# Second graph layer of a graph-attention and feed-forward kernel: its terms by feature blocks and earlier, its units by destination halves, and the last 1/z spread by TensorE

## The chip, the cores and the metric

The kernel runs on one core of one Trainium2 chip. The metric is the device time of one execution in microseconds (us), as the median of several. All data are float32 except where said.

## The reference, cut to what matters

Two graph-attention (GAT) layers over 1250 nodes and 41250 edges (loops included), then a soft mixture of 64 feed-forward experts. Only the border between the two GAT layers is touched.

```
def gat_layer(x, W, a_src, a_dst, bias, src, dst, heads, out_c, concat):
    h = (x @ W).reshape(n, heads, out_c)
    al_s = einsum('nhc,hc->nh', h, a_src);  al_d = einsum('nhc,hc->nh', h, a_dst)
    e = leaky_relu(al_s[src] + al_d[dst], 0.2)
    m = segment_max(e, dst);  ex = exp(e - m[dst]);  z = segment_sum(ex, dst)
    alpha = ex / (z[dst] + 1e-16)
    out = segment_sum(h[src] * alpha[:, :, None], dst)        # + bias
h   = elu(gat_layer(layernorm(x), W1, ..., heads=8, out_c=96, concat=True))
out = gat_layer(h, W2, ..., heads=1, out_c=768, concat=False)
x   = x + out;   x = x + experts(layernorm(x))
```

## The kernel before

The 1250 nodes are 10 tiles (NT) of 125 (NP). Edges are a dense count matrix, source by destination (CNT3).

**First layer.** It is done in 16 blocks (NBLK): block b is head b % 8 on destination half b // 8. A block has 10 units, one per source tile. A unit is four operations in a pipeline: ScalarE `upper` (a Relu), GpSimd `add` (adds a row spread over all partitions), ScalarE `exponential` into PSUM (`XB`, two buffers), VectorE `weighted` (times the counts, into `PR`, three buffers), and TensorE `gather`, which accumulates 97 rows by 626 destinations into `OUTB` (row 0 is the sum z). Each float32 matmul stands as two records in the trace, so a unit's gather is x4. After a block ScalarE's `sums_out` takes `OUTB` out, and only then can the next block's gather begin. 1/z then goes a long way: TensorE turns z into columns (`turn_z`), VectorE takes the reciprocal (`columns`), TensorE turns it back (`turn_rows`), VectorE copies it out (`row_out`), the sync engine (SP) writes it to memory and reads it back spread over 112 partitions (`spread_rows`), GpSimd multiplies (`scaled`). ScalarE's `below`, two operations, and VectorE's `elu` follow, and SP moves the block's 96 rows to their place in `O1T`, features by nodes (`regroup`). The first destination half of `O1T`, tiles 0 to 4, is full after block 7; the second, tiles 5 to 9, after block 15.

In block b, GpSimd does `scaled(b - 2)` after its third add (k == 2), ScalarE does `sums_out(b - 1)` at k == 1 and `below(b - 2)` at k == 5, VectorE `elu(b - 2)` at k == 8. `running_max` of later blocks keeps VectorE busy up to block 12; in blocks 14 and 15 there is none.

**Second layer.** `terms2` gives the two attention terms of a node tile: 6 matmuls of 2 columns (one per 128 features, KD = 6) into PSUM bank 0. Tiles 0 to 4 are done inside blocks 14 and 15 (k in 1, 4, 7), tiles 5 to 9 after block 15 and after two tiles of projection. ScalarE takes them out (`terms2_out`). `project` makes h @ W2, tile by tile, in two halves of 384 columns (12 records each) that alternate between PSUM banks 6 and 7; ScalarE's `projected` stores each half, and a bank's next half waits for that. From the terms two rows are made and spread through memory: al_d (`row2_out(0)`, `ADB2`), and the shift (`row2_out(1)`, `RB2`), which needs `running_max2` over all 10 tiles, ten transposes (L1482) and four small VectorE operations. Then come 20 units (NUNIT2) as in a block, each on one source tile and one destination half; unit n is tile n // 2, half n % 2. ScalarE does them between the stores of the projection. `gather2` sums them: 10 destination tiles of 20 matmuls, of which the first waits for every unit and every stored half. VectorE's `finish2(i)` adds x, which is loaded anew (`X2`, over the place of `O1T`) and to which GpSimd first adds the bias, ten tiles in a row (L555). `gather2(2)` waits for `finish2(0)`, since they share PSUM banks.

**The queue of SP** is one order written out by hand. Its tail: rows of the second layer, then a wait for all of the second layer's units (`p_ready`), the loads of ln_g, ln_b and the first expert bias (L446, L447), a wait for the last projection (`h2_psum`), the load of x (L450), the load of phi (L451). Then, once `gather2` is over, the expert weights, 384 loads of 1.5 MB in a ring of three buffers.

```
446:                sp.dma_start(v, a).then_inc(par_in, 16)
449:            for a, b in ((0, 112), (112, NP)):
450:                sp.dma_start(X2[a:b, :, 0:D], x.rearrange("(t p) d -> p t d", p=NP)[a:b, :, :]).then_inc(x_again, 16)
```

## Time and profile before

| | us |
|---|---|
| median of 3 runs (lowest to highest) | 2429.97 (2429.24 to 2432.37) |
| the profiled execution | 2434.23 |
| its span in the profile | 2431.9 |
| last gather of block 15 ends | 572.5 |
| last projection ends | 668.0 |
| first gather2 starts | 668.8 |
| last gather2 ends, expert weights start to load | 806.0 |

The profile page divides the span into engines and lines; times inside it count from the span's start. PE is TensorE, PEld its weight loads, DVE VectorE, ACT ScalarE, POOL GpSimd. TensorE's clock has two levels, 2.4 GHz (1.00 in the rows) and 1.2 GHz (0.50). The execution that was profiled is 4.3 us longer than the median of the runs.

### The profile page before, as it was taken

To read this page: it belongs to the slowest core of one execution; us is meant where nothing else is said; L and a number is where in the kernel's file an instruction comes from. 1 tells how busy PE (TensorE), PEld (TensorE's weight loads), DVE (VectorE), ACT (ScalarE), POOL (GpSimd) and SP (SyncE) were. 2 spreads that over 40 slices of the span, in tenths; PEclk is the share of its full clock that TensorE was granted. 3 is DMA by queue.
4 is the path that set the end of the run, shared out by engine and by line. 5 is a ranking of instruction groups with operands and counts; after the bars stand their busy time and mean duration, and the time that the engine had idled before them with its cause. 6 is when DMAs were issued, how large, how long until landed. Compare 5 with 4: busy or idle time off the path is not lost.

```text
span 2431.9 us, 22068 instructions
## 1 busy us (share of the span) xinstructions
PE 1781.8 (73%) x9066; PEld 797.7 (33%) x9066; DVE 808.0 (33%) x1357; ACT 496.3 (20%) x705; POOL 332.8 (14%) x263
## 2 busy tenths in 40 slices
PE   5994777779999888776676666676666776765666
PEld 4652443446565444222122122122222222221122
DVE  6998999974324222110110011011111111100102
ACT  1222888883511112010010010010010010000000
POOL 1122677772420000000000000000000000000000
PEclk8997888888999998888889888988898888877987
DMA  5001211111140300699999999999999999999997
GB/s 160 1 1 30 77 54 49 52 58 41 30 115 1 156 0 1 256 425 425 425 424 425 425 425 425 425 422 425 425 411 425 425 415 425 425 414 425 425 424 295
DMA packets 125188, 649.65 MB, mean 267 GB/s; under 512 B 9832, under 2 KB 12916, under 8 KB 125087
## 3 DMA queue, kind: packets, MB, share of 16 engines
q1 hardware_dynamic: 123431, 645.87, 65.5%
q10 hardware_dynamic: 1656, 2.37, 0.4%
q8 instruction: 72, 1.18, 0.2%
q14 instruction: 29, 0.24, 0.0%
HBM read 640.37 MB, written 3.98 MB: 265 GB/s over the span
## 4 chain that ended last, share of the span: by engine, by line
DMA 46%; PE 29%; DVE 6%; ACT 4%; issue 3%; SPq 1%; POOL 1%; DVEq 0%; ACTq 0%
DMA arena<-in_L_ffn_w_dram 45%; PE ps L1687 6%; PE ps L1500 5%; PE ps L1655 5%; PE ps L1550 5%; PE ps L1411 2%; PE ps L1462 2%; DVE arena L1037 1%; ACT ps L657 1%; DVE ps L996 1%; SPq L470 1%; ACT arena L648 1%; DMA arena<-row_dram 1%; PE ps L1578 1%; PE ps L1615 1%
## 5 line engine op out<-in xcount | busy, mean ns | idle before, releaser
L1655 PE MATMUL ps<-arena 128*32 128x512 f32 x2304 | 342.8, 740 | 231.9 <-DMA arena<-in_L_ffn_w_dram 229.8
L1687 PE MATMUL ps<-arena 128*32 128x384 f32 x3072 | 354.4, 617 | 194.8 <-DMA arena<-in_L_ffn_w_dram 194.8
L1411 PE MATMUL ps<-arena 125*97 125x313 f32 x640 | 229.8, 507 | 56.6 <-DVE arena L1037 52.7
L1265 DVE SCALAR_TENSOR_TENSOR arena<-ps,arena 125x384 f32<-125x384 f32 x160 | 98.9, 618 | 507.7 <-PE ps L1615 505.5
L1687 PEld LDWEIGHTS ps<-arena 128*32 128x32 f32 x3072 | 107.9, 132 | 425.9 <-DMA arena<-in_L_ffn_w_dram 246.8
L529 POOL TENSOR_TENSOR arena<-arena 125x626 f32<-125x626 f32 x160 | 221.3, 1407 | 63.9 <-ACT arena L648 46.0
L1655 PEld LDWEIGHTS ps<-arena 128*32 128x32 f32 x2304 | 76.9, 127 | 451.0 <-DMA arena<-in_L_ffn_w_dram 261.4
L571 POOL COPY arena<-arena 128x384 f32<-128x384 f32 x14 | 8.3, 622 | 1177.2 <-PE ps L1655 1050.5
L1210 DVE RECIPROCAL arena<-ps 128x1 f32<-128x1 f32 x8 | 1.3, 168 | 505.5 <-PE ps L1578 505.5
L1411 PEld LDWEIGHTS ps<-arena 125*97 125x97 f32 x640 | 114.4, 192 | 156.8 <-DVE arena L1037 64.5
L657 ACT ACTIVATE ps<-arena 125x626 f32<-125x626 f32 x160 | 124.6, 779 | 75.6 <-DVE arena L1037 56.9
L1037 DVE SCALAR_TENSOR_TENSOR arena<-ps,arena 125x626 f32<-125x626 f32 x160 | 128.2, 803 | 28.7 <-ACT ps L657 28.7
L1500 PE MATMUL ps<-arena 125*125 125x384 f32 (+1 forms) x400 | 130.4, 486 | 0.8 <-ACT arena L680 0.8
L648 ACT ACTIVATE arena<-arena 125x626 f32<-125x626 f32 x160 | 128.2, 803 | 5.8 <-DMA arena<-al_dram 5.8
L1578 PE MATMUL ps<-arena 125*128 125x384 f32 (+1 forms) x320 | 126.1, 521 | 2.6 <-DVE arena L1192 2.6
L1615 PE MATMUL ps<-arena 128*125 128x384 f32 x320 | 125.4, 519 | 1.1 <-issue 1.1
L799 ACT ACTIVATE arena<-arena 128x1 f32<-128x1 f32 x8 | 1.6, 203 | 572.1 <-DVE arena L1218 572.1
L996 DVE SCALAR_TENSOR_TENSOR ps<-arena,ps 125x626 f32<-125x626 bf16 x128 | 111.1, 868 | 2.2
L1550 PE MATMUL ps<-arena 128*125 128x512 f32 x240 | 111.7, 625 | 0.0
L1357 PE MATMUL ps<-arena 128*125 128x392 f32 x240 | 88.9, 507 | 10.9 <-ACT arena L607 10.9
L1500 PEld LDWEIGHTS ps<-arena 125*125 125x125 f32 x400 | 74.3, 187 | 54.3 <-ACT arena L680 1.4
L921 DVE TENSOR_SCALAR arena<-arena 125x400 f16<-125x400 f16 x320 | 87.0, 344 | 14.7 <-PE ps L1328 14.6
(222 smaller groups left out, 1535.4 us busy)
## 6 DMA issues: line engine op xcount, KB each, us to landing
arena<-in_L_ffn_w_dram SPq DMA_DIRECT2D x384, 1536.0 KB, 15.9
arena<-in_x_dram SPq DMA_DIRECT2D x2, 3360.0 KB
arena<-al_dram SPq DMA_DIRECT2D x16, 313.0 KB, 4.0
arena<-row_dram SPq DMA_DIRECT2D x16, 312.5 KB, 3.8
arena<-row_dram SPq DMA_DIRECT2D x16, 273.4 KB, 4.4
out_dram<-arena SPq DMA_DIRECT2D x5, 672.0 KB
arena<-in_L_ffn_phi_dram SPq DMA_DIRECT2D x1, 3072.0 KB, 29.0
arena<-in_L_gnn_W_dram ACTq DMA_DIRECT2D x6, 384.0 KB, 10.8
```

The lines of the kernel that those rows point to most:

```text
L529: g.tensor_tensor(RL[u % 4], RL[u % 4], R2B[b % 3][0:NP, :], ALU.add).then_inc(summed, 1)
L648: a.activation(RL[u % 4], ADB[b % 2][0:NP, :], ACT.Relu, scale=1 - SLOPE, bias=ALSU[:, k, h:h + 1]).then_inc(upper_ready, 1)
L657: a.activation(XB[u % 2], two(RL[u % 4]), ACT.Exp, bias=ALSL[:, k, h:h + 1]).then_inc(e_ready, 1)
L996: v.scalar_tensor_tensor(out=MAXB, in0=edges, scalar=al, in1=MAXB, op0=ALU.add, op1=ALU.max).then_inc(max_step, 1)
L1037: v.scalar_tensor_tensor(out=two(PR[u % 3]), in0=XB[u % 2], scalar=1.0, in1=two(CNT3[:, k, base:base + HSP]), op0=ALU.min, op1=ALU.mult).t ...
L1411: last = m.matmul(OUTB[:, f, :], H1[:, k, b % HEADS, :], PR[u % 3][:, HS2 * f:HS2 * f + HS2], start=(k == 0), stop=(k == NT - 1))
L1500: last = m.matmul(ps[0:NP, 4 + 2 * s + f, 0:HALF + f], P2[k][:, NP * i:NP * i + NP], H2[:, k, f * HALF:f * HALF + HALF + f], start=(k == 0 ...
L1550: last = m.matmul(ps[0:NP, 2 + 2 * (i % 2) + f, :], XCT[i % 2][:, k, :], PHT[:, k, 512 * f:512 * f + 512], start=(k == 0), stop=(k == KD - 1))
L1578: last = m.matmul(ps[:, b + f, 0:HALF + f], DC[:, k, :], X2[:, k, f * HALF:f * HALF + HALF + f], start=(k == 0), stop=(k == NT - 1))
L1615: m.matmul(ps[0:NP, 5 + q % NPB, 0:HALF], CTC[:, NP * i:NP * i + NP], YS[e % 4][:, f * HALF:f * HALF + HALF], start=True, stop=True).then_ ...
L1655: last = m.matmul(ps[32 * q:32 * q + 32, j, :], XGS[:, k, q, PSLOT * b:PSLOT * b + 32], RG[slot][:, q, 512 * j:512 * j + 512], start=(u == ...
L1687: last = m.matmul(ps[32 * q:32 * q + 32, 3 + f, 0:HALF], HTS[:, 2 * k + j, q, PSLOT * b:PSLOT * b + 32], RG[slot][:, q, D * j + HALF * f:D ...
```

## The change

Six things are changed together.

1. `terms2` of tiles 0 to 4 moves from blocks 14 and 15 to block 13 (k = 7, 8, 9) and block 14 (k = 0, 1); ScalarE's `terms2_out(0)` from block 15, k = 8, to block 14, k = 3.
2. `terms2` of tiles 5 to 9 runs by feature blocks: blocks 0 to 3 for all five tiles as soon as block 13 is regrouped, block 4 after block 14's, block 5 after block 15's. Only one half tile of projection stands between them, where two whole tiles stood ahead of all. The order of halves on ScalarE follows.
3. In blocks 14 and 15 `scaled(b - 2)` moves from k == 2 to k == 5, `below` from k == 5 to k == 8, `elu` from k == 8 to k == 9.
4. 1/z of block 15 no longer goes through memory: TensorE spreads z over 97 partitions by a matmul with a row of ones (`spread_z`, 2 matmuls of 313 columns), VectorE takes the reciprocal of all 97 x 626 and multiplies. One round of `spread_rows` falls away.
5. The 20 units go by destination halves (626, then 624 destinations): first all ten tiles of the first half, then of the second. ScalarE puts one store of the projection between them at a time.
6. `gather2` takes both column halves of a source tile in turn; its first destination tile waits unit by unit for the first half, the second for all. It begins on PSUM banks 6 and 7, and the transposes of the parameters (`turn_params`) follow `gather2(1)`, where they followed `gather2(0)`. The memset of `H2`'s ones moves ahead of the units on GpSimd.

The semaphores of three start-up steps are merged, and a row of ones is set there. SP's tail stands as it was.

```diff
@@ sync engine
-            for b in range(NBLK + 1):
+            for b in range(NBLK):
                 spread_rows(b + 2)
...
+            regroup(NBLK - 2)
             regroup(NBLK - 1)
@@ GpSimd
-                    if k == 2 and b >= 2:
+                    if k == (2 if b < NBLK - 2 else HT) and b >= 2:
                         scaled(b - 2)
             scaled(NBLK - 2)
-            scaled(NBLK - 1)
@@ ScalarE
-                    if k == 5 and b >= 2:
+                    if k == (5 if b < NBLK - 2 else NT - 2) and b >= 2:
                         below(b - 2)
-                    if k == NT - 2 and b == NBLK - 1:
+                    if k == 3 and b == NBLK - 2:
                         terms2_out(0)
...
             for n in range(NUNIT2):
                 if n + 2 < NUNIT2:
                     upper2(n + 2)
                 exponential2(n)
-                if n % 5 == 4:
-                    projected(5 + n // 5)
+                while out < 7 + (2 * NT - 7) * (n + 1) // (NUNIT2 - 1):
+                    projected(out)
+                    out += 1
@@ VectorE
-            columns(NBLK + 2)
-            row_out(NBLK + 2)
+            dve.wait_ge(zb_psum, 1)
+            c.step(v.reciprocal(two(RZB[(NBLK - 1) % 2][0:HC + 1, :]), ZB))
+            v.scalar_tensor_tensor(out=OR[(NBLK - 1) % 3], in0=OR[(NBLK - 1) % 3], scalar=1.0, in1=RZB[(NBLK - 1) % 2][0:HC + 1, :],
+                                   op0=ALU.mult, op1=ALU.mult).then_inc(last_scaled, 1)
             elu(NBLK - 2)
@@ TensorE
+            def spread_z():
+                pe.wait_ge(o_ready, NBLK)
+                pe.wait_ge(p_ready, NUNIT)
+                for f in range(2):
+                    last = m.matmul(ZB[:, f, :], ONER, OR[(NBLK - 1) % 3][0:1, HS2 * f:HS2 * f + HS2], start=True, stop=True)
+                last.then_inc(zb_psum, 1)
...
-            turn_z(NBLK - 1)
-            turn_rows(NBLK + 2)
+            spread_z()
+            late = range(HT, NT)
+            regrouped(NBLK - 3)
+            terms2(late, range(4))
             project(0)
+            regrouped(NBLK - 2)
+            terms2(late, (4,))
+            regrouped(NBLK - 1)
+            terms2(late, (5,)).then_inc(al2_psum, 1)
             project(1)
-            regrouped(1)
-            terms2(range(HT, NT))
...
-            pe.wait_ge(p_ready, NUNIT + NUNIT2)
...
+                if i == 1:
+                    pe.wait_ge(p_ready, NUNIT + NUNIT2)
+                for k in range(NT):
+                    if i == 0:
+                        pe.wait_ge(p_ready, NUNIT + k + 1)
+                    for f in range(2):
```

The order of instructions shows three places. In the rows of TensorE a gather is two matmuls `97x313`, `125x2` is `terms2` (6 for a tile), `125x384` a matmul of `project` (6 for a half), `10x125` turns rows, `125x1` turns z, `125x125` are the transposes of the maxima.

On TensorE, from the turned rows of block 13 on, before:

```order
L1417 MATMUL ps<-arena 10x125
L1411 MATMUL ps<-arena 97x313 x10
L1426 MATMUL ps<-arena 125x2 x6
L1411 MATMUL ps<-arena 97x313 x6
L1401 MATMUL ps<-arena 125x1 x5
L1426 MATMUL ps<-arena 125x2 x6
L1411 MATMUL ps<-arena 97x313 x4
L1417 MATMUL ps<-arena 10x125
```

The same place now:

```order
L1425 MATMUL ps<-arena 10x125
L1419 MATMUL ps<-arena 97x313 x2
L1442 MATMUL ps<-arena 125x2 x6
L1419 MATMUL ps<-arena 97x313 x2
L1442 MATMUL ps<-arena 125x2 x6
L1419 MATMUL ps<-arena 97x313 x2
L1442 MATMUL ps<-arena 125x2 x6
L1419 MATMUL ps<-arena 97x313 x2
L1442 MATMUL ps<-arena 125x2 x6
L1419 MATMUL ps<-arena 97x313 x2
L1442 MATMUL ps<-arena 125x2 x6
L1419 MATMUL ps<-arena 97x313 x6
```

Five gathers, three of block 13 and two of block 14, followed one another, and tiles of terms stood after the fifth and the eighth (and in three more places up to the end); now a tile stands after each of these five gathers, and none in what follows.

On TensorE, from the last gathers of block 15 to the second turned row of the second layer, before:

```order
L1411 MATMUL ps<-arena 97x313 x6
L1401 MATMUL ps<-arena 125x1 x5
L1417 MATMUL ps<-arena 10x125
L1462 MATMUL ps<-arena 125x384 x24
L1426 MATMUL ps<-arena 125x2 x30
L1469 MATMUL ps<-arena 10x125
L1462 MATMUL ps<-arena 125x384 x12
L1482 MATMUL ps<-arena 125x125 x10
L1462 MATMUL ps<-arena 125x384 x6
L1469 MATMUL ps<-arena 10x125
```

The same place now (L1435, `97x313 x2`, is `spread_z`):

```order
L1419 MATMUL ps<-arena 97x313 x6
L1435 MATMUL ps<-arena 97x313 x2
L1442 MATMUL ps<-arena 125x2 x20
L1459 MATMUL ps<-arena 125x384 x6
L1442 MATMUL ps<-arena 125x2 x10
L1459 MATMUL ps<-arena 125x384 x6
L1464 MATMUL ps<-arena 10x125
L1459 MATMUL ps<-arena 125x384 x6
L1502 MATMUL ps<-arena 125x125 x10
L1459 MATMUL ps<-arena 125x384 x6
L1464 MATMUL ps<-arena 10x125
L1459 MATMUL ps<-arena 125x384 x96
```

Four halves of the projection stood ahead of all terms; one half stands among them now.

On ScalarE, the end of the second layer's units, before (L680 stores a half of the projection, L722 and L729 are a unit's two operations, L749 belongs to the parameters):

```order
L729 ACTIVATE ps<-arena 125x2x313 [waits p_ready,summed]
L722 ACTIVATE arena<-arena 125x626 [waits e_ready]
L729 ACTIVATE ps<-arena 125x2x313 [waits p_ready,summed]
L722 ACTIVATE arena<-arena 125x626 [waits e_ready]
L729 ACTIVATE ps<-arena 125x2x313 [waits p_ready,summed] x3
L680 ACTIVATE arena<-ps 125x384 [waits h2_psum] x4
L749 COPY arena<-ps 128x384 [waits par_psum]
```

The same place now (L687 stores a half, L729 and L736 are a unit's two operations):

```order
L729 ACTIVATE arena<-arena 125x624 [waits e_ready]
L736 ACTIVATE ps<-arena 125x2x312 [waits p_ready,summed]
L687 ACTIVATE arena<-ps 125x384 [waits h2_psum]
L736 ACTIVATE ps<-arena 125x2x312 [waits p_ready,summed]
L687 ACTIVATE arena<-ps 125x384 [waits h2_psum]
L736 ACTIVATE ps<-arena 125x2x312 [waits p_ready,summed]
L757 COPY arena<-ps 128x384 [waits par_psum]
```

The last four stores stood behind all units; now the last unit stands behind the last store.

## Rows read from the trace of the kernel before

**Rows 1.** The page's chain that ended last, shares of the span by line.

```profile
DMA arena<-in_L_ffn_w_dram 45%; PE ps L1687 6%; PE ps L1500 5%; PE ps L1655 5%; PE ps L1550 5%; PE ps L1411 2%; PE ps L1462 2%; DVE arena L1037 1%; ACT ps L657 1%; DVE ps L996 1%; SPq L470 1%; ACT arena L648 1%; DMA arena<-row_dram 1%; PE ps L1578 1%; PE ps L1615 1%
```

**Rows 2.** Timeline of TensorE: start, length, instructions [idle before <- what ended it].

```profile
527.77 3.70 PE L1411 MATMUL ps<-arena 125*97 125x313 f32 x12 [0.45 <-DVE arena L1037]
...
539.21 4.49 PE L1411 MATMUL ps<-arena 125*97 125x313 f32 x8 [2.08 <-DVE arena L1037]
...
557.32 2.35 PE L1411 MATMUL ps<-arena 125*97 125x313 f32 x8 [0.96 <-ACT arena L664]
559.51 1.37 PE L1426 MATMUL ps<-arena 128*125 128x2 f32 x12
...
574.61 17.34 PE L1462 MATMUL ps<-arena 128*125 128x384 f32 x48
591.79 8.64 PE L1426 MATMUL ps<-arena 128*125 128x2 f32 x60
...
600.86 10.61 PE L1462 MATMUL ps<-arena 128*125 128x384 f32 x24
```

**Rows 3.** Timeline of GpSimd: the multiply by 1/z of blocks 12, 13 and 14.

```profile
534.73 1.30 POOL L535 TENSOR_TENSOR arena<-arena 97x626 f32<-97x626 f32 x1 [4.03 <-DMA arena<-row_dram]
...
557.06 1.29 POOL L535 TENSOR_TENSOR arena<-arena 97x626 f32<-97x626 f32 x1 [6.62 <-DMA arena<-row_dram]
...
573.78 1.29 POOL L535 TENSOR_TENSOR arena<-arena 97x626 f32<-97x626 f32 x1 [5.09 <-DMA arena<-row_dram]
```

**Rows 4.** Stretches: length, busy of PE, PEld, DVE, ACT, POOL, PEclk, DMA share, GB/s.

```profile
540.00:545.00 5.00, 5.00 (x15) 2.92 (x13) 2.31 (x4) 4.97 (x8) 4.39 (x5) 0.50 0.00 0
...
594.00:596.00 2.00, 2.00 (x21) 2.00 (x20) 0.00 (x0) 0.00 (x0) 0.00 (x0) 1.00 0.00 0
596.00:598.00 2.00, 2.00 (x12) 2.00 (x12) 0.00 (x0) 0.00 (x0) 0.00 (x0) 0.52 0.00 0
```

**Rows 5.** Timeline of ScalarE: the two operations of a unit, the last store of the projection.

```profile
562.00 0.80 ACT L648 ACTIVATE arena<-arena 125x626 f32<-125x626 f32 x1
562.71 0.77 ACT L657 ACTIVATE ps<-arena 125x626 f32<-125x626 f32 x1
...
668.00 0.49 ACT L680 ACTIVATE arena<-ps 125x384 f32<-125x384 f32 x1 [3.38 <-PE ps L1462]
```

**Rows 6.** Timeline of VectorE: two reciprocals, between them the second half of `running_max2`.

```profile
574.25 0.19 DVE L1016 RECIPROCAL arena<-ps 125x5 f32<-125x5 f32 x1 [3.07 <-PE ps L1401]
...
600.95 7.74 DVE L1086 SCALAR_TENSOR_TENSOR arena<-arena 125x1250 f32<-125x1250 bf16 x5
...
772.06 0.75 DVE L1133 RECIPROCAL arena<-arena 128x96 f32<-128x96 f32 x1 [0.35 <-ACT arena L761]
```

**Rows 7.** Issue to landing: line L413 (regrouping); first expert bias, us last.

```profile
DMA to landing us min/median/max: 2.5/2.7/3.4
...
arena<-in_L_ffn_b_dram SPq DMA_DIRECT2D x1, 384.0 KB, 5.1
```

**Rows 8.** Timeline of SP: the first and last load of parameters, and x.

```profile
659.34 0.50 SPq L446 DMA_DIRECT2D arena<-in_L_ffn_ln_g_dram  x1
...
660.53 1.32 SPq L447 DMA_DIRECT2D arena<-in_L_ffn_b_dram  x1
668.00 0.96 SPq L450 DMA_DIRECT2D arena<-in_x_dram  x2
```

**Rows 9.** GpSimd, VectorE and TensorE at the start of gather2: timelines.

```profile
690.55 16.39 POOL L555 TENSOR_TENSOR arena<-arena 125x768 f32<-125x768 f32 x10 [21.88 <-DMA arena<-in_x_dram]
...
692.20 0.16 DVE L1114 TENSOR_SCALAR arena<-ps 125x1 f32<-125x1 f32 x1 [32.89 <-POOL arena L555]
...
694.83 0.21 DVE L1121 BATCH_NORM_AGGREGATE arena<-arena 125x2 f32<-125x12 f32 x1
...
668.77 13.16 PE L1500 MATMUL ps<-arena 125*125 125x384 f32 x40 [0.81 <-ACT arena L680]
...
684.19 26.11 PE L1500 MATMUL ps<-arena 125*125 125x384 f32 x80
```

More of the change, by code:

```diff
@@ L57 @@
 NBLK = 2 * HEADS
-NCONST = 3 + 1
+NCONST = 3 + 2
 NUNIT = NBLK * NT
@@ L68 @@
 NPB = 3
+SPLIT2 = ((0, HSP), (HSP, NODES - HSP))
 class Chain:
@@ L703, in _ @@
             below(NBLK - 2)
+            below(NBLK - 1)
             projected(0)
-            below(NBLK - 1)
+            terms2_out(1)
             projected(1)
-            terms2_out(1)
             def row2_out(q):
@@ L737, in _ @@
             upper2(1)
-            projected(4)
+            for n in range(4, 7):
+                projected(n)
+            out = 7
             for n in range(NUNIT2):
@@ L742, in _ @@
                 exponential2(n)
-                if n % 5 == 4:
-                    projected(5 + n // 5)
-            for i in range(9, NT):
-                projected(i)
+                while out < 7 + (2 * NT - 7) * (n + 1) // (NUNIT2 - 1):
+                    projected(out)
+                    out += 1
             act.wait_ge(par_psum, 1)
@@ L1095, in _ @@
                     running_max2(HT * n + k)
-                if n == 0:
-                    elu(NBLK - 1)
+                    if n == 0 and k == 0:
+                        elu(NBLK - 1)
             dve.wait_ge(max2T_psum, 1)
@@ L1138, in _ @@
             for i in range(NT):
-                finish2(i, i % 2)
+                finish2(i, (i + 1) % 2)
                 if 2 <= i < 2 + ST // 2:
@@ L1421, in _, with terms2, regrouped, project @@
                 turn_rows(b)
-            def terms2(tiles):
-                for i in tiles:
-                    for k in range(KD):
-                        last = m.matmul(ps[0:NP, 0, 2 * i:2 * i + 2], O1T[:, k, NP * i:NP * i + NP], W2C[:, k, :], start=(k == 0), stop=(k == KD - 1))
-                    if i % HT == HT - 1:
-                        last.then_inc(al2_psum, 1)
-            def regrouped(n):
-                for r in range(2):
-                    pe.wait_ge(o1T_in[r], 16 * REGROUPED[r][HEADS // 2 * (n + 1)])
+            def spread_z():
[4 more added lines that the diff above has]
+                last.then_inc(zb_psum, 1)
+            def terms2(tiles, blocks):
+                for k in blocks:
+                    for i in tiles:
+                        last = m.matmul(ps[0:NP, 0, 2 * i:2 * i + 2], O1T[:, k, NP * i:NP * i + NP], W2C[:, k, :], start=(k == 0 and i == tiles[0]), stop=(k == KD - 1),
+                                        skip_group_check=True)
+                return last
+            def regrouped(b):
+                for r in range(2):
+                    pe.wait_ge(o1T_in[r], 16 * REGROUPED[r][(b - r) // 2 + 1])
+            def project(n):
+                i, f = n // 2, n % 2
+                if n < 2:
+                    pe.wait_ge(o_ready, NBLK)
+                else:
+                    pe.wait_ge(h2_stored, n - 1)
+                for k in range(KD):
+                    last = m.matmul(ps[0:NP, 6 + f, 0:HALF], O1T[:, k, NP * i:NP * i + NP], W2A[:, k, f, 0:HALF], start=(k == 0), stop=(k == KD - 1), skip_group_check=True)
+                last.then_inc(h2_psum, 1)
+            def turn_rows2(q, v):
+                m.transpose(ROWP2[q], v, IDENT[0:NP, 0:NP]).then_inc(row2_psum, 1)
             for b in range(NBLK):
@@ L1483, in _ @@
             last.then_inc(max2T_psum, 1)
-            project(3, (0,))
+            project(3)
             pe.wait_ge(cols2_ready, 1)
             turn_rows2(1, COLS2)
-            project(3, (1,))
-            for i in range(4, NT):
-                project(i)
+            for n in range(4, 2 * NT):
+                project(n)
             pe.wait_ge(h2_stored, 2 * NT)
             pe.wait_ge(h2_ones, 1)
-            pe.wait_ge(p_ready, NUNIT + NUNIT2)
             def gather2(i, s):
@@ L1525, in _ @@
             for i in range(NT):
-                gather2(i, i % 2)
-                if i == 0:
+                gather2(i, (i + 1) % 2)
+                if i == 1:
                     turn_params()
```

96 lines of the change are left out of this document (44 added, 52 removed).

## The prediction

> **What bounds the kernel now.** I read the page's chain first, then the timelines of the engines from 527 to 700, then the DMA queue of SP. Almost half of the chain is the expert weights [rows 1]. They start to load when `gather2` is over, at 806.0, and whatever brings that moment forward or back should reach the end one to one. Ahead of it the limit changes three times.
>
> In blocks 14 and 15 GpSimd stands still for 4.03 and 6.62 us at `scaled`, because 1/z of the block has not come back from memory [rows 3], and its adds for all later units wait behind. At the first of these TensorE runs dry for 2.08 us, and then its clock is low: two gathers take 4.49 us from 539.2, where they take 2.35 at 557.3 [rows 2]; the whole stretch from 540 to 545 is at 0.50 with TensorE busy throughout [rows 4].
>
> From the last gather (T0 = 572.5) to `gather2` (668.8) TensorE is the limit, 96.3 us. A half tile of projection takes 3.87 us at the full clock: 3.38 of waiting and 0.49 of storing on ScalarE, which only follows [rows 5]. The 30 matmuls of the late terms take 8.64 us; 12 records take about 1.2 in the blocks [rows 2], 60 would take 6. Within them the clock falls from 1.00 to 0.52 [rows 4], and the two halves behind them take 10.61 rather than 7.74 [rows 2]. GpSimd's and VectorE's units are done 9 us before the last projection, as the load of the parameters, which waits for them, shows (659.3 against 668.0) [rows 8].
>
> From 668.8 on TensorE is the limit again, but only just. x is ordered when the last projection ends, 668.0 [rows 8], lands at 690.55, the first add of b2 takes till 692.20, and `finish2(0)` till 695.04. `gather2(2)`, which needs that, could start at 684.26 + 12.92 = 697.2, where `gather2(1)` ends: the two are one row of x80 without a gap [rows 9]. So x has 2.15 us to spare.
>
> **Part A: blocks 13 to 15.** From 527.77 TensorE has five gathers at 1.1 and now five tiles of terms at 1.2 between them [rows 2], so it is busy up to 539.5. ScalarE comes to `terms2_out(0)` after the unit k = 3 of block 14, at about 537.4, and waits for the fifth tile until 539.5: a new wait, with the units behind it. From there a unit costs ScalarE its two operations, 1.42 us [rows 5], GpSimd about as much. `scaled(12)` now comes after the sixth add, at 536 or later, and its row is there at 534.7 [rows 3]: no stall; for `scaled(13)` the same. Block 14 then ends with 5.9 units from 543.1, `below` (two operations, 1.5) ahead of the last: 551.8, and `sums_out` lets block 15 begin at 553.6, where it began at 557.3 [rows 2]. Block 15 is ten units at 1.42, with `below` again ahead of the last: 14.2 where it took 15.2. T0 comes 4.7 sooner at the full clock. TensorE idles some 2 us at each end of a block, which before was enough for the low clock; block 15 can catch up most of that, as gathers take 1.1 of 1.42. I take -4.0. Bounds: -5 with nothing lost, +3 if the slow stretch from 538 to 551, which held gathers and terms mixed, comes again with 10 us of terms and gathers mixed one to one.
>
> **Part B: from T0 to gather2.** Counted from T0. `sums_out` and `spread_z` (4 records of 313 columns, as a gather, 1.1): to 2.2. `elu(13)` now comes after the last `weighted`, its second piece is ordered at 0.3 and lands up to 3.4 later at worst, 2.7 as a rule [rows 7]: terms may start near 3.4. 40 records: 4.1 at the full clock, 7 at the low one. The half tile `project(0)`: 3.9, or 6.7 at the low clock, 10.61 - 3.87 [rows 2].
>
> On VectorE the reciprocal is new. 5 columns take 0.19 and 96 take 0.75 [rows 6], so 6.1 ns a column and 4.0 us for 626. With the multiply and `below`, `elu(14)` ends at 7.9 and `elu(15)` near 10.3, where it ended at 14.6; its rows land at 13.4. Terms of blocks 4 and 5 are over at 14.4 (full clock) or 18.5 (low). The Trainium skill, "VectorE: DVE Perf Modes", section "Walkthrough: the 8-slice pipeline in each mode", has Reciprocal as an iterative divide with a repeat count of 8. At 0.96 GHz that makes 5.2 us (an estimate from that page), 1.2 more than the rows give, and the sum 1.2 higher at most.
>
> Then `project(1)`, the turned row, `project(2)`. `running_max2` of tiles 5 to 9 needs 0.4 + 7.74 [rows 6] after 16.4, when VectorE is free of the first five, so 24.5: at the full clock TensorE waits 2.0 for it, at the low clock not at all. Transposes 1.1, 17 more halves 65.8, stores and start 0.8. Sum: 92.3 at the full clock throughout, 94.9 with the low clock from 2 to 15. TensorE has done little from T0 - 2 on, idles twice, then does terms: the low clock is the nearer case. I take 94.6, that is -1.7 against 96.3; bounds -4 and +1. The sum is the same work as before; what is saved is mostly the low clock after the terms and the 1.0 less of waiting for z.
>
> The units do not set the end of this part: 20 x 1.42 of ScalarE and 13 stores between them are 35 us in a window of 50. But ScalarE now has the last unit behind the last store.
>
> **Part C: what was queued behind the units.** SP's tail is unchanged: parameters wait for all units, x waits for the parameters' orders. Before, that was past 9 us ahead of the last projection. Now the last unit's exponential comes 0.4 after the last projection's end E, the exponential and `weighted` take 0.8 each: E + 2.0. Then 2.5 us of issue (659.34 to 661.85) [rows 8]: x is ordered at E + 4.55, not at E. The parameters are in flight too: the last of them lands 5.1 after its order [rows 7], 3.7 after x's order. How much that delays x lies between 0 and 3.7; I take 1.5, since they are a sixth of the bytes of x and phi. So x lands 6.05 later against `gather2`'s start, 2.15 was spare, and TensorE stands still for 3.9 us ahead of `gather2(2)`. After an idle of 2.08 the clock was low for long [rows 2]; at the low clock a `gather2` loses up to 1.7 in its first 3.5 us. Together +5.6. Bounds: 0, if x loads so much faster that the shift is hidden, and +9, with 3.7 and a full clock loss.
>
> The Trainium skill, "DMA: Bandwidth & Descriptors", section "Queues, rings and completion order", says that on each DMA engine descriptors are consumed in ring order. By that x starts only when the parameters' descriptors are through, the stall becomes 6.1, and the sum 2.2 higher, 2432.2.
>
> **At nothing:** the memsets and merged semaphores at the start (GpSimd waits there for the edges anyway), the alternating halves in `gather2` (the gathers of the first layer alternate banks too, 313 columns at 1.1 per four), the transposes of the parameters one place later (same 2.3 us, and the phi transposes wait for phi, which lands some 10 us before they need it).
>
> **Sum.** -4.0 - 1.7 + 5.6 = -0.1 on the profiled execution's 2434.2 (span 2431.9), which lies 4.3 above the median of 2429.97. The difference carries over: 2429.9, rounded to 2430.
>
> **Rivals.**
> 1. The load of x is no limit. Its 22.5 us in the rows are long for 3.75 MB; if it takes 18 with the start moved, the wait of part C is gone and the front's gain stands: -5.7, 2424. Against it: nothing in the change makes the load faster. With a gain in front at its best end the same.
> 2. Slower: the low clock takes hold in block 13 or 14, where terms (which let the clock fall within 5 us at 596) now alternate with gathers for 12 us, and keeps TensorE the limit to the end of block 15. It decides from the point where the slow stretch is longer than the 13 us of before: +3 rather than -4, with part C 2437.
> 3. The change does not do what it says in front: the wait of ScalarE at `terms2_out(0)` and the late `below` take back what the stalls gave, T0 moves by 1 only, and part C stands: 2433; with ring order 2435.
>
> **Chances.** The forecast, everything within 0.2% (4.9 us, about what a measurement of this kernel tells from no change), with the mild forms of all rivals: 0.57. Rival 1 in full: 0.23. Rivals 2 and 3 with the late x: 0.20. So faster 0.23, same 0.57, slower 0.20. The range takes in rival 1 and most of rival 2: 2423 to 2437.
>
> **What would show it.** A: no idle of more than 1 us at `scaled` in blocks 14 and 15, the last gather of block 15 ending near 568.5, PEclk 1.00 from 530 to 550. B: `gather2` starting 94 to 95 us after it, a reciprocal of 4 us, TensorE without idle after the transposes. C: the load of x ordered 4.5 us after the last projection, and an idle of about 4 us ahead of the third `gather2`, released by VectorE and behind it x. The prediction is wrong if that idle is missing, or if the slow clock lasts through block 15.

## The result, and the profile after

| | median us (lowest to highest) | runs |
|---|---|---|
| before | 2431.17 (2425.30 to 2434.61) | 20 |
| after | 2435.78 (2431.95 to 2446.00) | 20 |

The changed kernel is slower: ratio 1.0026, with a 95% interval of 1.0017 to 1.0035. The forecast was no change, 2430. The time lies inside the range of 2423 to 2437, but a change was measured where none was forecast: the interval is all above 1, and its middle is past the 0.2% within which the forecast had put the time. The profiled execution took 2435.9, its span is 2433.9, against 2434.2 and 2431.9 before.

The same three stretches are compared here as in the prediction: from the first gather after the turned rows of block 13 to the end of the last gather (T0), from T0 to the first `gather2`, and `gather2` itself.

| us | before | after | forecast of the difference | found |
|---|---|---|---|---|
| first gather after the turn of block 13 | 527.8 | 529.8 | | +2.0 (ahead of the change) |
| from there to T0 (part A) | 44.8 | 44.4 | -4.0 | -0.3 |
| T0 to the first `gather2` (part B) | 96.2 | 94.5 | -1.7 | -1.8 |
| `gather2`, all ten (part C) | 137.2 | 142.5 | +5.6 | +5.3 |
| from there to the end of the span | 1625.9 | 1622.7 | none | -3.2 |

Parts B and C came as forecast in this trace, part A did not. (One trace has its own chance in part A, as the experiments show.) The 2.0 us at the start and the -3.2 at the end are not put down to the change. At 242 us the two traces were within 0.4 of each other; over all fourteen traces of this document the stretch starts between 526.2 and 530.4, and what follows `gather2` takes 1622.0 to 1627.2, neither in an order that follows the edits. So the span of one trace can't give the price of a part; the ratios of many executions do, and the three stretches show where it arises.

**Part A.** The timeline of TensorE after the change, in the columns of [rows 2]:

```profile
529.82 1.30 PE L1419 MATMUL ps<-arena 125*97 125x313 f32 x4 [0.45 <-DVE arena L1045]
530.96 1.37 PE L1442 MATMUL ps<-arena 128*125 128x2 f32 x12
532.18 1.27 PE L1419 MATMUL ps<-arena 125*97 125x313 f32 x4
...
537.11 2.38 PE L1419 MATMUL ps<-arena 125*97 125x313 f32 x4
539.29 2.52 PE L1442 MATMUL ps<-arena 128*125 128x2 f32 x12
541.67 2.38 PE L1419 MATMUL ps<-arena 125*97 125x313 f32 x4
...
546.23 5.37 PE L1419 MATMUL ps<-arena 125*97 125x313 f32 x12
...
560.18 7.20 PE L1419 MATMUL ps<-arena 125*97 125x313 f32 x20 [1.49 <-DVE arena L1045]
```

A gather and a tile of terms together take 2.36 us at first (529.82 to 532.18) and 4.56 from 537.11 on (to 541.67). There is no idle time between them: the idle time of 2.08 in [rows 2] is gone, as forecast, but the clock is low all the same. The stretches say it of the clock itself (length, PE busy, PEclk, DMA share, GB/s):

```profile
530.00:535.00 5.00, 5.00 (x34) 1.00 0.48 111
535.00:540.00 5.00, 5.00 (x25) 0.66 0.40 123
540.00:545.00 5.00, 5.00 (x20) 0.50 0.02 3
545.00:550.00 5.00, 5.00 (x15) 0.50 0.00 0
550.00:555.00 5.00, 5.00 (x23) 0.97 0.00 0
```

TensorE counts as busy throughout and is granted 1.2 GHz nevertheless, from about 537 to 550. The level rises again within the three gathers that follow the last tile. ScalarE waits for the fifth tile 6.90 us, where 2.1 was forecast:

```profile
546.40 0.18 ACT L692 ACTIVATE arena<-ps 125x10 f32<-125x10 f32 x1 [6.90 <-PE ps L1442]
```

On GpSimd the multiplies by 1/z stand without an idle time, where [rows 3] has 4.03 and 6.62 us. In their place stands an idle time behind ScalarE:

```profile
540.38 1.29 POOL L540 TENSOR_TENSOR arena<-arena 97x626 f32<-97x626 f32 x1
547.37 7.03 POOL L534 TENSOR_TENSOR arena<-arena 125x626 f32<-125x626 f32 x5 [5.70 <-ACT arena L652]
...
563.80 1.30 POOL L540 TENSOR_TENSOR arena<-arena 97x626 f32<-97x626 f32 x1
```

**Part B.** TensorE from T0 on:

```profile
575.22 1.29 PE L1435 MATMUL ps<-arena 1*97 1x313 f32 x4 [0.96 <-ACT arena L668]
577.05 8.04 PE L1442 MATMUL ps<-arena 128*125 128x2 f32 x40 [0.54 <-DMA arena<-arena]
584.96 5.53 PE L1459 MATMUL ps<-arena 128*125 128x384 f32 x12
590.32 2.24 PE L1442 MATMUL ps<-arena 128*125 128x2 f32 x20
...
600.88 1.35 PE L1502 MATMUL ps<-arena 125*125 125x125 f32 x10 [0.36 <-DVE arena L1096]
...
606.06 62.11 PE L1459 MATMUL ps<-arena 128*125 128x384 f32 x192
```

The 40 records of the late terms take 8.04 us, near the 7 that were given to the low clock, and the wait ahead of the transposes is 0.36. VectorE's reciprocal over 97 rows is 4.07 us long, against 4.0 from [rows 6] and 5.2 from the estimate by the Trainium skill, "VectorE: DVE Perf Modes", "Walkthrough: the 8-slice pipeline in each mode"; the trace decides for the rows:

```profile
576.55 4.07 DVE L1083 RECIPROCAL arena<-ps 97x626 f32<-97x626 f32 x1 [2.87 <-PE ps L1435]
```

**Part C.** SP's queue, for [rows 8]:

```profile
670.24 0.50 SPq L450 DMA_DIRECT2D arena<-in_L_ffn_ln_g_dram  x1
...
672.06 1.30 SPq L454 DMA_DIRECT2D arena<-in_x_dram  x2
```

and TensorE, for [rows 9]:

```profile
668.75 26.15 PE L1522 MATMUL ps<-arena 125*125 125x384 f32 x80 [0.58 <-ACT arena L687]
...
700.54 14.84 PE L1522 MATMUL ps<-arena 125*125 125x384 f32 x40 [3.31 <-DVE arena L1129]
```

GpSimd shows when x has landed:

```profile
695.99 16.39 POOL L559 TENSOR_TENSOR arena<-arena 125x768 f32<-125x768 f32 x10 [32.75 <-DMA arena<-in_x_dram]
```

The parameters go out 2.1 us after the last projection (668.2), x 3.9 after it, and x lands 23.9 after its order (22.5 before). TensorE stands still for 3.31 us ahead of the third `gather2`, which then takes 14.84, where each of the two in the row of x80 takes 13.1. In the page's chain the load of x now has a share that it did not have in [rows 1]:

```profile
DMA arena<-in_L_ffn_w_dram 47%; PE ps L1709 5%; PE ps L1677 5%; PE ps L1572 5%; PE ps L1522 4%; PE ps L1459 3%; PE ps L1419 2%; ACT ps L661 1%; DVE arena L1045 1%; DVE ps L1004 1%; ACT arena L652 1%; DMA arena<-in_x_dram 1%; SPq L474 1%; DMA arena<-row_dram 1%; PE ps L1442 1%
```

### The profile page after: what moved, and what is told of

It is laid out like the page before. It is cut to its first block, busy times and chain, and to the rows that moved or that the text cites. A ratio compares the mean times of both kernels' runs of the same rounds, so it can differ in the third digit from the quotient of the medians.

```text
span 2433.9 us, 22050 instructions
## 1 busy us (share of the span) xinstructions
PE 1780.0 (73%) x9064; PEld 798.1 (33%) x9064; DVE 814.3 (33%) x1357; ACT 495.2 (20%) x705; POOL 332.8 (14%) x263
## 4 chain that ended last, share of the span: by engine, by line
DMA 49%; PE 26%; DVE 6%; ACT 3%; issue 3%; SPq 1%; POOL 1%; DVEq 0%; ACTq 0%; POOLq 0%
DMA arena<-in_L_ffn_w_dram 47%; PE ps L1709 5%; PE ps L1677 5%; PE ps L1572 5%; PE ps L1522 4%; PE ps L1459 3%; PE ps L1419 2%; ACT ps L661 1%; DVE arena L1045 1%; DVE ps L1004 1%; ACT arena L652 1%; DMA arena<-in_x_dram 1%; SPq L474 1%; DMA arena<-row_dram 1%; PE ps L1442 1%
```

## The experiments

Two theories stood after the traces. The first: the terms of the first tiles, crowded between gathers, bring TensorE's clock down and cost what part A should gain. The second: the late load of x alone makes the loss. They exclude each other only if one of them is the whole of it. Each ratio below is to the kernel before, timed in turn with it on the same chip, with its 95% interval. (The medians of before in the four groups were 2431.17, 2429.72, 2429.67 and 2430.18. A ratio need not equal the quotient of two medians; the two differ by up to 0.1% here.)

**x loaded ahead of the parameters** (the changed kernel; undoes part C alone).

```diff
@@ sync engine
+            sp.wait_ge(h2_psum, 2 * NT)
+            for a, b in ((0, 112), (112, NP)):
+                sp.dma_start(X2[a:b, :, 0:D], ...).then_inc(x_again, 16)
             sp.wait_ge(p_ready, NUNIT + NUNIT2)
             for v, a in zip(LDP, (ln_g, ln_b)):
                 sp.dma_start(v, a).then_inc(par_in, 16)
             sp.dma_start(LDB, fb1).then_inc(par_in, 16)
-            sp.wait_ge(h2_psum, 2 * NT)
-            for a, b in ((0, 112), (112, NP)):
-                sp.dma_start(X2[a:b, :, 0:D], ...).then_inc(x_again, 16)
```

> The changed kernel with one thing else: the load of x stands ahead of the parameters' loads and of the wait for the units, so it is ordered when the last projection ends. Theory late x (the third gather2 waits 3.3 us for x and then runs 1.7 us longer at the low clock): both go, 5 us less than the changed kernel, about 1 to 2 us above or below the kernel before. Rival expert weights (the loss lies in how the experts' loads fall, not in x): no change against the changed kernel, the idle goes but the time stays.

Measured: 2429.48, ratio 1.0004 (0.9990 to 1.0018). Against the changed kernel's 1.0026 that is 0.22% back, and the idle time ahead of the third `gather2` is gone. TensorE in this kernel:

```profile
664.96 26.15 PE L1522 MATMUL ps<-arena 125*125 125x384 f32 x80 [0.58 <-ACT arena L687]
...
693.37 13.21 PE L1522 MATMUL ps<-arena 125*125 125x384 f32 x40
```

`gather2` as a whole takes 137.5 us again. What follows from this: part C is a loss and has about the size that it was given. It is not the whole, since what is left is no faster than before, although parts A and B were to gain 5.7.

**The early terms back in their places**, with their fetch (the changed kernel; undoes item 1 of the change).

```diff
@@ ScalarE
-                    if k == 3 and b == NBLK - 2:
+                    if k == NT - 2 and b == NBLK - 1:
                         terms2_out(0)
@@ TensorE
-                    n = NT * (b - NBLK + 3) + k - HT - 2
+                    n = 3 * (b - NBLK + 2) + k // 3 if b >= NBLK - 2 and k in (1, 4, 7) else -1
```

> The changed kernel with the terms of tiles 0 to 4 back in blocks 14 and 15 (k = 1, 4, 7) and their output at block 15, k = 8. Theory mixed terms (terms and gathers one to one let the clock fall at 537, and that eats what the missing stalls give): clock at 1.00 through block 14, last gather some 4 us earlier, 4 us less than the changed kernel. Rival low clock anyway (the clock falls in blocks 13 to 15 wherever the terms stand, since TensorE idles between units): the last gather moves by less than 1 us and the time stays.

Measured: 2428.98, ratio 0.9993 (0.9981 to 1.0004). Here stood the larger surprise, in the trace: part A's stretch is 37.5 us, 7.3 less than before, where the forecast for the whole of part A had been 4.0. The clock of TensorE in it:

```profile
535.00:540.00 5.00, 5.00 (x28) 1.00 0.32 94
540.00:545.00 5.00, 5.00 (x27) 0.85 0.02 3
545.00:550.00 5.00, 5.00 (x25) 0.81 0.17 45
550.00:555.00 5.00, 4.04 (x21) 1.00 0.19 60
```

**Both edits together.**

> Both edits together on the changed kernel. Theories late x and mixed terms add up: 9 us less than the changed kernel, some 5 less than the kernel before. If only late x holds: 5 less than the changed kernel, level with the one before.

Measured: 2422.96, ratio 0.9971 (0.9961 to 0.9981). The two losses add up, so both theories hold, each for its part. This kernel beats both: by the ratios 7 us less than before and 13 less than the changed one.

**x late, in the kernel before** (part C alone).

```diff
@@ sync engine
             sp.wait_ge(p_ready, NUNIT + NUNIT2)
+            sp.wait_ge(h2_stored, 2 * NT)
             for v, a in zip(LDP, (ln_g, ln_b)):
                 sp.dma_start(v, a).then_inc(par_in, 16)
             sp.dma_start(LDB, fb1).then_inc(par_in, 16)
+            sp.wait_ge(par_in, 48)
             sp.wait_ge(h2_psum, 2 * NT)
```

> The kernel before, with the load of x ordered late alone: the parameters wait for the last store of the projection, and x waits until they have landed, some 6.7 us after the last projection. Theory late x: x lands at about 28.5 us after the first gather2's start rather than 21.8, TensorE idles 4.6 us ahead of the third gather2 and loses up to 1.7 us by the clock: 5 to 6 us more than the kernel before. Rival expert weights: the idle appears, the time moves by less than 2 us.

Measured: 2435.16, ratio 1.0018 (1.0007 to 1.0028). The whole loss of part C can be had without the rest of the change. This edit delays the order of x by more than the change did, 6.5 us after the last projection (665.94) instead of 3.9, but with the parameters landed x lands at nearly the same distance from it: 28.2 us, against 27.8 in the changed kernel. Its trace shows x ordered at 672.40, the same idle time, and the same slow `gather2` behind it:

```profile
698.67 14.88 PE L1502 MATMUL ps<-arena 125*125 125x384 f32 x40 [3.33 <-DVE arena L1123]
```

**The late scalings alone**, in the kernel before (item 3 of the change, half of part A).

```diff
@@ GpSimd
-                    if k == 2 and b >= 2:
+                    if k == (2 if b < NBLK - 2 else HT) and b >= 2:
                         scaled(b - 2)
@@ ScalarE
-                    if k == 5 and b >= 2:
+                    if k == (5 if b < NBLK - 2 else NT - 2) and b >= 2:
                         below(b - 2)
@@ VectorE
-                    if k == NT - 2 and b >= 2:
+                    if k == (NT - 2 if b < NBLK - 2 else NT - 1) and b >= 2:
                         elu(b - 2)
```

> The kernel before with one edit: in blocks 14 and 15 the scaling on POOL, the activation `below` on ACT and the elu on VectorE behind it come later in their block, as in the change (part A, the half that takes POOL's stalls away). Nothing else of the change. In the run that undid the early terms (terms_back) the stretch from the turn of block 13 to the end of the last gather took 37.5 us, against 44.8 before and 44.4 in the changed kernel. If this edit alone is what shortened it, this kernel is about 7 us faster than before: 2424, ratio 0.997, with no idle time of 2 us on PE around 539 and the granted clock at 1.00 in most of 535 to 550. If only my forecast's 4 us is right for it, 2427. If it needs the rest of the change, 2431, no difference.

Measured: 2424.42, ratio 0.9969 (0.9959 to 0.9979), part A's stretch again 37.5 us. TensorE's timeline, against the 2.08 idle and 4.49 busy of [rows 2]:

```profile
536.04 1.37 PE L1426 MATMUL ps<-arena 128*125 128x2 f32 x12
537.27 3.39 PE L1411 MATMUL ps<-arena 125*97 125x313 f32 x12
...
542.54 4.02 PE L1411 MATMUL ps<-arena 125*97 125x313 f32 x8
```

Three edited lines are worth all that the best version gains. (0.31% is 7.5 us; the medians of this group are 5.3 apart.)

**The early terms alone**, in the kernel before (item 1).

```diff
@@ ScalarE
-                    if k == NT - 2 and b == NBLK - 1:
+                    if k == 3 and b == NBLK - 2:
                         terms2_out(0)
@@ TensorE
-                    if b >= NBLK - 2 and k in (1, 4, 7):
-                        i = 3 * (b - NBLK + 2) + k // 3
+                    i = NT * (b - NBLK + 3) + k - HT - 2
+                    if 0 <= i < HT:
                         if i == 0:
```

> The kernel before with one edit: the terms of the first five tiles behind five gathers in a row from block 13's gather 7 on, and their fetch on ACT in block 14, as in the change; the scalings stay where they were. If the early terms cost 7 us by themselves, whatever else stands there, 2438, ratio 1.003. If they cost what they do because they bring the clock to its low level, and the kernel before was at it in block 14 anyway (0.50 in 540 to 550) for its idle time of 2 us, the two share one stretch: 2431 to 2434, ratio 1.000 to 1.001.

Measured: 2431.32, ratio 1.0008 (0.9997 to 1.0020), part A's stretch 45.8 us against 44.8. Without the late scalings the early terms cost little, because the kernel before loses a stretch at the low clock in block 14 in any case. The prices of the two edits don't add up one by one: the crowded terms cost their full price only once the stalls are gone.

**Part A alone**, both edits above in the kernel before.

> The kernel before with the whole of part A of the prediction (early terms on PE with their early fetch, late scalings) and nothing of parts B and C. The prediction gave it 4.0 us: 2426 to 2427, ratio 0.998. By the runs so far the early terms give back what the late scalings gain (-0.31% by themselves), where they stand behind five gathers in a row: 2430 to 2432, ratio 0.9995 to 1.0005, the stretch from the turn of block 13 to the end of the last gather about 42 to 45 us, with the clock at 0.50 in a stretch of 5 to 15 us of it.

Measured: 2434.23, ratio 1.0018 (1.0006 to 1.0029): worse than I had expected after the runs before it. In its trace the clock fell by the second gather and stayed low through all that followed:

```profile
526.34 1.30 PE L1411 MATMUL ps<-arena 125*97 125x313 f32 x4 [0.45 <-DVE arena L1037]
527.47 1.37 PE L1426 MATMUL ps<-arena 128*125 128x2 f32 x12
528.70 2.21 PE L1411 MATMUL ps<-arena 125*97 125x313 f32 x4
530.70 2.52 PE L1426 MATMUL ps<-arena 128*125 128x2 f32 x12
```

Part A's stretch was 48.5 us here. The trace of the changed kernel, with 44.4, had caught a late fall, at about 537.

**The fetch late** (the changed kernel; ScalarE's `terms2_out(0)` back in block 15, the terms still early). This separates the clock from ScalarE's wait of 6.9 us.

```diff
@@ ScalarE
-                    if k == 3 and b == NBLK - 2:
+                    if k == NT - 2 and b == NBLK - 1:
                         terms2_out(0)
```

> The changed kernel with one edit: ACT fetches the first five tiles' sums in block 15 instead of block 14, so its wait of 6.9 us, and POOL's idle 5.7 us behind it, go; the early terms on PE stay. Theory 1, the clock: PE had no idle time between 530 and 557, ran at the low level from 537 to 550, and will do so again; only the 1.5 to 1.9 us in which PE then waits for units (557.4 and 560.2) are gained, perhaps with the dip of the clock behind them: 2432 to 2434, ratio to the kernel before 1.0005 to 1.001, and the clock at 0.50 in 540 to 545. Theory 2, the fetch: ACT's wait is what cost the gain: 2429, ratio 0.999.

Measured: 2435.54, ratio 1.0028 (1.0016 to 1.0040), no better than the changed kernel. The theory of the fetch falls, and so does the small gain that I had expected under the other one. ScalarE's wait was only a picture of TensorE's slowness; with the fetch gone it waits at another place, 7.3 us at `sums_out`:

```profile
540.97 0.87 ACT L668 ACTIVATE arena<-ps,arena 97x626 f32<-97x626 f32 x1 [7.32 <-PE ps L1419]
```

In this trace the clock was low for all five pairs:

```profile
531.61 2.52 PE L1442 MATMUL ps<-arena 128*125 128x2 f32 x12
533.99 2.38 PE L1419 MATMUL ps<-arena 125*97 125x313 f32 x4
536.17 2.52 PE L1442 MATMUL ps<-arena 128*125 128x2 f32 x12
...
552.23 6.21 PE L1419 MATMUL ps<-arena 125*97 125x313 f32 x12
```

It had fallen in the gather ahead of the first tile, so here the crowded terms did not bring the low level; it lasted through all of them.

**The early terms spread out** (the changed kernel; the first tile again behind block 13's gather 7, but three or four gathers from one tile to the next).

```diff
@@ TensorE
-                    n = NT * (b - NBLK + 3) + k - HT - 2
+                    n = {(13, 7): 0, (14, 1): 1, (14, 4): 2, (14, 7): 3, (15, 1): 4}.get((b, k), -1)
```

and the fetch late, as above.

> The changed kernel with the first terms as early as in the change (the first behind block 13's gather 7), but behind every third gather, in block 13 (7), 14 (1, 4, 7) and 15 (1), and fetched in block 15. Theory 1, the clock falls because two-column products stand behind each of five gathers in a row: spread so, it does not, and the stretch is as short as with the terms back in their place: 2429, ratio 0.999. Theory 2, it is the early place: no better than the changed kernel with the late fetch, 2433 to 2436, ratio 1.001 to 1.002.

Measured: 2430.51, ratio 1.0008 (0.9997 to 1.0019), against 1.0028 (1.0016 to 1.0040) with the terms crowded and all else the same; the two intervals just touch. The stretch is 36.4 us instead of 50.0, with the clock at 1.00 in every slice from 530 to 560, of which these are three:

```profile
535.00:540.00 5.00, 5.00 (x29) 1.00 0.00 0
540.00:545.00 5.00, 5.00 (x31) 1.00 0.01 3
545.00:550.00 5.00, 4.04 (x24) 1.00 0.37 105
```

The early moment of the first tile alone does not bring the loss, then. But the test doesn't part crowding from moment for the rest: four of the five tiles now stand at the very places of before (block 14, k = 1, 4, 7, and block 15, k = 1), and only one stands early. That the crowding costs the time rests on the traces, where pairs of gather and tile run at the low level; five crowded tiles at another moment were not tried. Whether spread early terms are as good as terms in their old place (0.9993) this pair leaves open; the intervals overlap.

**Part B alone** (the changed kernel without its parts A and C).

> The changed kernel without part A (terms of the first tiles and scalings at the places of before) and without part C (x loaded ahead of the parameters): what is left is the 1/z by PE, the late terms by blocks, and the units by destination halves. The prediction gave it 1.7 us between the last gather and the first gather of the second layer: ratio 0.9993, 2429.5. If nothing of it reaches the end, 1.000. An interval of a tenth of a per cent can hardly part these two by the total; the stretch between the two gathers can, in the trace: 94.5 us against 96.2 in the kernel before.

Measured: 2428.54, ratio 0.9993 (0.9983 to 1.0003), just the ratio of the forecast; but the interval takes in 1. In the trace the stretch from T0 to `gather2` is 93.9 us. The reciprocal took 4.07 again.

**The units' end earlier** (the changed kernel; ScalarE does the last four stores behind all units).

```diff
@@ ScalarE
-                while out < 7 + (2 * NT - 7) * (n + 1) // (NUNIT2 - 1):
+                while out < 7 + (2 * NT - 11) * (n + 1) // (NUNIT2 - 1):
                     projected(out)
                     out += 1
+            for n in range(out, 2 * NT):
+                projected(n)
```

> The changed kernel with one edit: ACT keeps the last four stores behind all units, so the units end some us before the last projection, and the parameters, which wait for the units, are out before it; x stays behind the parameters in SP's order. If x is late because its order waits behind the parameters' wait and orders (part C), x is ordered within 1 us of the last projection, the idle time of 3.3 us ahead of the third gather of the second layer shrinks below 1 us, and the time comes to 2431 to 2432, ratio 1.000 to 1.001. If the parameters' packets ahead of x are what delays it, it stays at 1.002.

Measured: 2432.49, ratio 1.0011 (0.9997 to 1.0025). SP's queue stands in its old order, and x is no longer late:

```profile
658.33 0.60 SPq L451 DMA_DIRECT2D arena<-in_L_ffn_b_dram  x1
670.59 0.94 SPq L454 DMA_DIRECT2D arena<-in_x_dram  x2
```

`gather2` takes 137.5 us with no idle time ahead of the third. So what made x late in the change is that the last unit had slid behind the last store, with the parameters waiting for it and x behind the parameters.

**Spread early terms and x first.**

> The changed kernel with two edits: the first tiles' terms as early as in the change but behind every third gather (as in terms_thin), and x loaded ahead of the parameters (as in x_first). Theory 1, only the crowding of the terms and the late x cost time: what these edits gave singly, 0.18% and 0.22% against the changed kernel's +0.26%, adds up to -0.14%, and if the spread terms are worth as much as the terms back in their place, it is -0.29%, 2422.5. Theory 2, the early place has a price of its own, whatever the spacing: clearly above -0.29%, -0.1% or more. The stretch from the turn of block 13 to the end of the last gather should take 36 to 38 us in the trace either way, with no idle time ahead of the third gather of the second layer.

Measured: 2424.58, ratio 0.9976 (0.9967 to 0.9985); part A's stretch 38.0 us, `gather2` 137.5. It beats both kernels too. Against x first with the terms crowded, 1.0004 (0.9990 to 1.0018), the intervals are apart, which makes the case against the crowded early terms stronger than the pair above did. (The two differ in the fetch as well, which gave no gain by itself.) It comes out between the two theories, 0.05% above the version with the terms in their old place, and the intervals overlap; a small price of the early place is neither shown nor excluded.

All traces together, each a single execution:

| kernel | ratio | part A's stretch | T0 to `gather2` | `gather2` |
|---|---|---|---|---|
| before | 1 | 44.8 | 96.2 | 137.2 |
| after | 1.0026 | 44.4 | 94.5 | 142.5 |
| x first | 1.0004 | 41.9 | 95.6 | 137.5 |
| terms back | 0.9993 | 37.5 | 94.2 | 142.7 |
| terms back, x first | 0.9971 | 35.8 | 95.3 | 137.5 |
| x late alone | 1.0018 | 44.1 | 96.2 | 142.5 |
| late scalings alone | 0.9969 | 37.5 | 94.5 | 137.2 |
| early terms alone | 1.0008 | 45.8 | 96.2 | 137.2 |
| part A alone | 1.0018 | 48.5 | 96.2 | 137.2 |
| fetch late | 1.0028 | 50.0 | 95.7 | 142.7 |
| terms spread | 1.0008 | 36.4 | 94.5 | 142.8 |
| part B alone | 0.9993 | 41.7 | 93.9 | 137.5 |
| units early | 1.0011 | 48.8 | 95.6 | 137.5 |
| terms spread, x first | 0.9976 | 38.0 | 94.5 | 137.5 |

Part A's stretch falls into groups. Five kernels have crowded early terms and late scalings: 41.9 to 50.0, mean 46.7. Five have spread terms and late scalings: 35.8 to 38.0, mean 37.0, clear of all others. Three have it as before: 41.7 to 44.8, mean 43.5, which overlaps the first group; one has the early terms alone, 45.8. The last column has two levels, 137.2 to 137.5 and 142.5 to 142.8, by whether x is late.

## Why the prediction was wrong

The step that failed is the -4.0 of part A. Alone it measured +0.18% (+0.06 to +0.29%), about +4.4 us. The forecast had bounds of -5 and +3, and the measured middle is beyond the upper one, though its interval (1.5 to 7 us) takes that bound in. Within part A it is the low clock under the crowded terms that was put at nothing in the -4.0, and it cost 5 to 12 us.

- *What the late scalings bring* was seen at the right place. They make 0.31% or 7.5 us by themselves, 7.3 in the trace: block 15 begins 22.9 us after the stretch began, where it was 29.6 before, and takes 14.6 instead of 15.2. The forecast's 4.7 "at the full clock" was for both edits, with ScalarE's new wait of 2.1 in it, so the two are not far apart. Its working has a slip, though: 5.9 units of 1.42 from 543.1, and 1.5 for `below`, end at 553.0 and not at 551.8, which leaves 3.5 of the 4.7.
- *What the crowded terms cost* was taken as a mere 1.2 us a tile beside gathers, and the low clock as something that two idle times at a block's ends might bring. In fact the low level came, or lasted, under the mix with TensorE busy. A pair of gather and terms then takes 4.56 us instead of 2.36, five pairs up to 11 us more, and ScalarE, GpSimd and VectorE, which need 1.4 for a unit, all wait. Block 15 could not catch that up: means of 46.7 and 37.0 us in the traces, 9.7 of cost where I had counted none. By the ratios four pairs of kernels, crowded against spread, differ by 0.20 to 0.49%, 5 to 12 us (fetch late against terms spread; x first against terms spread, x first; the changed kernel against terms back; part A alone against late scalings alone).
- This is rival 2 in its mechanism and nearly in its point: the slow stretch lasted from about 537 to 550, as long as before, in the changed kernel's own trace, and from 529 or 531 to 553 or 558 in three others. Its price of +3 with part C gave 2437, 1.2 above the median found. It had got a share of 0.20 with rival 3. It deserved more: in [rows 4] the clock fell while terms alone ran, and block 14 of before showed the low level in a stretch of gathers and terms. I read the second as the mark of the idle time only. Neither sign that was to show the prediction wrong appeared: the idle time ahead of the third `gather2` was there, and the slow clock ended before block 15. A slow clock that ends there costs the gain all the same.
- *ScalarE's new wait* (rival 3) was there and longer than forecast, 6.9 against 2.1 us, but it was no cause: moving the fetch gained nothing.

Part B held in the main: terms at the low clock (8.04 for 7, but the half tile behind them 5.53 for 6.7), a reciprocal of 4.07, 0.36 of wait at the transposes where none was forecast at the low clock, 94.5 in all for 94.6. Its own ratio is 0.9993, whose interval reaches 1. Over all traces the stretch has a mean of 94.9 with part B (nine kernels) and 95.9 without (five), so it may be worth nearer 1 us than 1.7. The late scalings without part B have 94.5 in this stretch as well, so single traces don't settle it, and no run shows that part B gains anything.

Part C held nearly term by term. The last unit was over 2.1 after the last projection (forecast 2.0), x was ordered 3.9 after it (4.55: SP needed 1.8 for three orders, not 2.5), its landing took 1.4 longer (1.5), the stall was 3.3 (3.9) and the clock behind it cost 1.7 (1.7); 0.3 more is the new `gather2` itself, 137.5 with x in time. Together +5.3 in the trace and +0.18% or 4.4 us by the totals of the kernel that has it alone. Rival 1, that x is no limit, falls: with x late the idle time stood in every trace, and with x in time in none. By the rule that descriptors are consumed in ring order on each DMA engine (the Trainium skill, "DMA: Bandwidth & Descriptors", "Queues, rings and completion order") the sum would have had 2.2 us more, with the parameters' 3.7 us fully ahead of x; the landing here was 1.4 us later, so in its size that reading did not come out. In its direction the trace with x ordered first agrees: the bias behind it landed 20.4 us after its order, where [rows 7] has 5.1.

The sum by ratios is +0.18 - 0.07 + 0.18 = +0.29%, where +0.26% was measured. So the time inside the range was luck in part: a gain of 4 that came out as a loss of 4 was not enough to leave a range whose upper end had been drawn for rival 2.

## What to carry to other kernels

Where a stall is to be filled, look at what fills it: matmuls of two columns one to one between the large ones went with a low level of TensorE's clock that cost more than the idle time did, and the same matmuls three or four gathers apart cost little. Where a change lengthens the last item of a chain, follow each hand-ordered queue that waits for that chain; putting the urgent load first, ahead of loads that nobody needs soon, cost one moved block of lines and gave 0.2%. And test the parts of a joint change one by one: here three edited lines alone made the kernel 0.31% faster, and the rest of the change turned that into 0.26% slower.

## What the runs showed of the hardware

- TensorE counted as busy in every microsecond of 540 to 550 in the changed kernel's trace and was granted 1.2 GHz. All six kernels that had tiles of terms (2 columns) one to one between gathers (313 columns) had the low level in that stretch. In three of the traces it came at the third or fourth tile, after over 6 us without idle time at 2.4 GHz; in the other three in the first gather, the first tile or the second gather, close behind the idle times of the turn, and it lasted through the mix. With it the length of the stretch varied, 41.9 to 50.0 us. With three or four gathers to one tile and no stall the level was 1.00 in most slices of 5 us; in three of those five traces one or two slices had 0.66 to 0.86, again with TensorE busy throughout.
- The level rose again only in the gathers without terms that follow the last tile, in each of these traces, between 547 and 558.
- The reciprocal of 626 columns takes 4.07 us; the 6.1 ns a column worked out from five and 96 columns had given 4.0.
- The load of x (3.75 MB) took 20.1 to 20.9 us where it was ahead of the parameters (ordered 2.0 us later) and of phi (3.9 later), 21.6 to 22.5 with the parameters landed and phi ordered 1.0 later, 23.3 to 23.9 with the parameters just ahead and phi 1.2 to 1.3 later. So what was ordered close behind the load may have delayed it about as much as what stood ahead; that is not shown, as nothing was varied there by itself.
